# Row maxima of the attention scores: zero-padded query copies against 32-row tiles

**Profiler page.** How to read it: one execution, slowest core, us unless ns; L and a number is a source line. 1 busy time by engine, 2 the same in 40 slices (tenths; PEclk the granted TensorE clock), 3 DMA queues, 4 the chain that set the end, 5 groups by cost and what they waited for, 6 DMA issues and landing times.

```text
span 209.9 us, 3196 instructions; the slowest of 8 cores (207.2 to 210.7 us)
## 1 busy us (share of the span) xinstructions
PE 174.7 (83%) x1205; PEld 127.5 (61%) x1205; DVE 121.2 (58%) x234; ACT 95.1 (45%) x192; POOL 71.5 (34%) x61
## 2 busy tenths in 40 slices
PE   7281199889999979999983998599859987999994
PEld 2060145566666546667773995388547664599994
DVE  5189961788677760115489568700564763647572
ACT  2123069812455436773871266232523464455540
POOL 5199806880000220304539004980398000000000
PEclk9858569999999999999996599999988999999999
DMA  6920000561726784205999100000000000000001
GB/s 124 289 107 0 0 0 0 127 137 29 180 60 153 230 204 167 98 0 195 287 290 347 83 0 6 0 2 0 0 3 0 0 3 0 0 0 3 0 0 50
DMA packets 5726, 16.66 MB, mean 79 GB/s; under 512 B 1440, under 2 KB 2128, under 8 KB 4816
## 3 DMA queue, kind: packets, MB, share of 16 engines
q1 hardware_dynamic: 5104, 15.84, 26.7%
q10 hardware_dynamic: 576, 0.61, 1.0%
q0 software_dynamic: 32, 0.02, 0.1%
HBM read 11.47 MB, written 0.26 MB: 56 GB/s over the span
## 4 chain that ended last, share of the span: by engine, by line
PE 59%; DVE 20%; DMA 6%; ACT 5%; SPq 5%; issue 3%; POOL 0%; ACTq 0%; DVEq 0%; POOLq 0%
PE psum L1151 7%; DVE x_nat L667 6%; PE psum L1015 4%; PE psum L900 4%; PE psum L893 4%; DVE xh L733 4%; DMA vec<-in_vec 4%; PE psum L1032 4%; PE psum L895 4%; PE psum L894 4%; PE psum L927 3%; PE psum L1171 3%; PE psum L1178 3%; DVE state L764 3%; DMA q<-max_rows 2%
## 5 line engine op out<-in xcount | busy, mean ns | idle before, releaser
L499 ACT ACTIVATE prob<-psum 128x1024 f32<-128x1024 f32 (+7 forms) x32 | 20.3, 648 | 15.9 <-PE psum L1019 15.6
L900 PE MATMUL psum<-blank 128*128 128x512 bf16 x85 | 25.0, 426 | 1.2 <-DVE blank L652 1.2
L702 DVE CUSTOM_DVE_ANT_0 psum<-psum,causal 128x1024 f32<-128x1024 f32 x16 | 19.8, 1239 | 9.6 <-PE psum L973 9.5
L1151 PE MATMUL psum<-state,wx_step 128*128 128x128 f32 x128 | 20.0, 322 | 4.6 <-DVE state L764 4.1
L1151 PEld LDWEIGHTS psum<-state,wx_step 128*128 128x128 f32 x128 | 18.7, 231 | 5.9 <-DVE state L764 5.2
L392 POOL TENSOR_TENSOR wt_lo<-wt,wt_hi 128x1024 fp32r<-128x1024 f32 x8 | 18.9, 2358 | 0.6
L1015 PE MATMUL psum<-q,k 128*128 128x512 f32 (+7 forms) x64 | 17.0, 347 | 0.2 <-DMA q<-max_rows 0.2
L900 PEld LDWEIGHTS psum<-blank 128*128 128x128 bf16 x85 | 8.7, 107 | 10.2 <-issue 3.8
L1015 PEld LDWEIGHTS psum<-q,k 128*128 128x128 f32 x64 | 10.4, 188 | 7.2 <-issue 5.1
L1032 PE MATMUL psum<-prob,vq 128*32 128x256 f32 (+7 forms) x256 | 14.3, 298 | 0.1
L420 ACT ACT_TABLE_LOAD x10 | 12.8, 1283 | 2.8 <-issue 2.6
(11 more groups left out here) (158 smaller groups left out, 402.8 us busy)
## 6 DMA issues: line engine op xcount, KB each, us to landing
wt<-in_wt SPq DMA_DIRECT2D x4, 1024.0 KB, 17.0
k<-k_hi SPq DMA_DIRECT2D x16, 128.0 KB
w<-in_w SPq DMA_DIRECT2D x2, 1024.0 KB, 8.2
x_nat<-in_x_nat SPq DMA_DIRECT2D x2, 512.0 KB, 8.7
q<-q_hi SPq DMA_DIRECT2D x16, 64.0 KB
k<-k_lo SPq DMA_DIRECT2D x8, 128.0 KB
wx<-in_wx SPq DMA_DIRECT2D x1, 1024.0 KB, 6.0
wo<-in_wo SPq DMA_DIRECT2D x1, 768.0 KB, 7.3
```

Of the source, the lines that this page charges most:

```text
L499: act.activation(prob[:, s % 3, :, :, q0:T], scores_of(s, q0), ACT.Exp, scale=SCALE).then_inc(prob_ready, 1)
L702: dve.tensor_tensor_reduce(scores, scores, causal[:], 1.0, LOW, ALU.add, ALU.max, accum_out=row_max[:, qd, h, 1:2]).then_inc(upper_max, 1)
L900: pe.matmul(bank(at), blank[:, 0:P], blank[:], start=True, stop=True)
L1151: mm = pe.matmul(bank(2 + t)[:, m * P:(m + 1) * P], wx_step[:, k, m * P:(m + 1) * P], state[:, n % 2, t, k], start=False, stop=m == KT - 1 ...
```

**Old kernel.**

| | before |
|---|---|
| time, median of 3 runs | 212.89 us (212.68 to 215.21) |
| profiled execution: span of the slowest core on the page | 209.9 us |
| spans of the 8 cores in that execution | 207.2 to 210.7 us |
| mean granted TensorE clock per core | 0.927 to 0.935 |
| PE busy / VectorE / ScalarE / GpSimd | 174.7 / 121.2 / 95.1 / 71.5 us |
| search products, upper L973 / lower L988 (39 to 76 us, with the ends modelled) | 32 x 444 ns / 16 x 479 ns |
| maxima, upper L702 / lower L705, VectorE | 16 x 1239 ns / 16 x 722 ns |
| PE busy and clock, 39 to 58 us | 17.33 of 19 us, 1.00 |
| PE busy and clock, 58 to 76 us | 16.75 of 18 us, 1.00 |

**Reference program.**

```python
x = x + attn_layer(layernorm(x), ...)     # inside: LN, causal attention, 8 steps of a tanh recurrence, GELU FFN
x = x + cross_attention(layernorm(x), ctx)
x = x + tree_ffn(layernorm(x))            # 8 trees of 255 nodes
# the part that the change touches (16 heads of 16 features):
q, k, v = (xn @ qkv_w + qkv_b) split by head
scores = einsum('bhqd,bhkd->bhqk', q, k) / sqrt(16)
attn_w = softmax(where(causal, -inf, scores))
attn = einsum('bhqk,bhkd->bhqd', attn_w, v)
```

**Modification.** The padded copies `q_apart` go, with their clearing, their filling and the semaphore `q_parted`. The search multiplies the 32 rows of the head's pair in `q_hi` by the same 32 rows of `k_hi`. The upper products take the four heads of a quad in the order 0, 2, 1, 3, the lower ones in the order 2, 0, 3, 1, so that the upper and the lower product of one slot lie in different row groups; the maxima are written to the places of their heads.

```diff
@@ -126,7 +126,6 @@
         bq_apart = sb("bq_apart", [P, KT, 2], F32, s_attn)
         q_hi = sb("q_hi", [P, KT, 2, T], F32, s_attn)
         q_lo = sb("q_lo", [P, KT, 2, T], F32, s_attn)
-        q_apart = sb("q_apart", [P, KT, HT, T], F32R, s_attn)
         q2 = sb("q2", [P, QUADS * 2, 2, T], F32R, s_attn)
         causal = sb("causal", [P, SEQ], F32, s_attn)
         strip = sb("strip", [P, STRIP], F32, s_attn)
@@ -185,7 +184,6 @@
         blank_set, xn_more = sem("blank_set"), sem("xn_more")
         keys_one, values_one, xvalues_one = sem("keys_one"), sem("values_one"), sem("xvalues_one")
 
-        q_parted = sem("q_parted")
         upper_ps, lower_ps, upper_max, lower_max, max_turned, max_kept = [
             sem(n) for n in ("upper_ps", "lower_ps", "upper_max", "lower_max", "max_turned", "max_kept")]
         stack_in = [sem(f"stack_in{i}") for i in range(QUADS)]
@@ -245,6 +243,13 @@
                 at = 6 if s >= AFTER_SEARCH and s % 4 == 2 else 0
                 return psum[:, at:at + 2, 0:2 * (T - q0)].rearrange("p a (e n) -> p a e n", e=2)
             return bank(2)[:, 0:4 * (T - q0)].rearrange("p (a e n) -> p a e n", a=2, e=2)
+
+        UPPER_HEAD, LOWER_HEAD = (0, 2, 1, 3), (2, 0, 3, 1)
+
+        def rows_of_head(qd, h):
+
+            pair = 2 * qd + h // 2
+            return rows_of_pair(pair), pair // 4, h % 2
 
         def lower_bank(j):
 
@@ -331,7 +336,6 @@
         @block.gpsimd
         def _(pool):
             pool.dma_start(strip[:], a["strip"]).then_inc(strip_in, 16)
-            pool.memset(q_apart[:, 1].bitcast(F32), 0.0).then_inc(q_parted, 1)
             pool.wait_ge(strip_in, 16)
             pool.tensor_copy(strip_b[:], strip[:]).then_inc(masks_set, 1)
             pool.wait_ge(ident_in, 16)
@@ -359,14 +363,6 @@
                 at = slice(c * HALF, (c + 1) * HALF)
                 pool.wait_ge(k_whole, i + 1)
                 pool.tensor_tensor(k_lo[:, m, at], k_lo[:, m, at], k_hi[:, m, at], ALU.subtract).then_inc(k_low, 1)
-
-            pool.wait_ge(q_high, 4)
-            pool.wait_ge(k_low, 4)
-            for pair in range(3, HEADS // 2):
-                pool.wait_ge(q_parted, KT + pair)
-                at, m, h = rows_of_pair(pair), pair // 4, 2 * (pair % 4)
-                pool.tensor_copy(q_apart[at, m, h:h + 2], q_hi[at, m]).then_inc(q_parted, 1)
-            pool.wait_ge(q_parted, KT + HEADS // 2)
 
             pool.wait_ge(own_rs, 1)
             for t in range(NT):
@@ -420,13 +416,6 @@
                 act.activation(unused[:, column:column + 1], v_("eps"), function)
 
             load_table(ACT.Sqrt, 0)
-
-            def part_queries(pair):
-
-                act.wait_ge(q_high, 4)
-                act.wait_ge(q_parted, KT)
-                at, m, h = rows_of_pair(pair), pair // 4, 2 * (pair % 4)
-                act.activation(q_apart[at, m, h:h + 2], q_hi[at, m], ACT.Copy).then_inc(q_parted, 1)
 
             def deviations(c):
                 act.wait_ge(n1_mom, NT + 4 * c + 4)
@@ -473,9 +462,7 @@
             for e in range(2):
                 keep_queries(rounded(q_hi), e, q_high)
             deviations(1)
-            part_queries(0)
             scaled_keys(0)
-            part_queries(1)
             keep_queries(q_lo, 0, q_whole)
             keep_keys(0, rounded(k_hi), k_high)
             scaled_keys(1)
@@ -485,7 +472,6 @@
                 keep_keys(i, rounded(k_hi), k_high)
                 keep_keys(i, k_lo, k_whole)
             load_table(ACT.Exp, 1)
-            part_queries(2)
 
             def keep_maxima(qd):
                 act.wait_ge(max_turned, qd + 1)
@@ -650,7 +636,6 @@
         @block.vector
         def _(dve):
             dve.memset(blank[:], 0.0).then_inc(blank_set, 1)
-            dve.memset(q_apart[:, 0].bitcast(F32), 0.0).then_inc(q_parted, 1)
 
 
             def moments(n, x):
@@ -700,10 +685,10 @@
                 dve.wait_ge(upper_ps, j + 1)
                 scores = psum[:, 6:8, :].rearrange("p b n -> p (b n)")
                 dve.tensor_tensor_reduce(scores, scores, causal[:], 1.0, LOW, ALU.add, ALU.max,
-                                         accum_out=row_max[:, qd, h, 1:2]).then_inc(upper_max, 1)
+                                         accum_out=row_max[:, qd, UPPER_HEAD[h], 1:2]).then_inc(upper_max, 1)
                 dve.wait_ge(lower_ps, j + 1)
                 dve.tensor_tensor_reduce(bank(lower_bank(j)), bank(lower_bank(j)), causal[:, HALF:SEQ], 1.0, LOW, ALU.add, ALU.max,
-                                         accum_out=row_max[:, qd, h, 0:1]).then_inc(lower_max, 1)
+                                         accum_out=row_max[:, qd, LOWER_HEAD[h], 0:1]).then_inc(lower_max, 1)
 
 
             for m in range(KT):
@@ -965,12 +950,13 @@
 
                 qd, h = j // 4, j % 4
                 m = tile_of(qd)
-                pe.wait_ge(q_parted, KT + j // 2 + 1)
+                at, m, e = rows_of_head(qd, UPPER_HEAD[h])
+                pe.wait_ge(q_high, 4)
                 pe.wait_ge(k_high, 3 + m)
                 if j > 0:
                     pe.wait_ge(upper_max, j)
                 for c in range(2):
-                    mm = pe.matmul(bank(6 + c), q_apart[:, m, j % HT, P:T], rounded(k_hi[:, m, c * HALF:(c + 1) * HALF]),
+                    mm = pe.matmul(bank(6 + c), rounded(q_hi[at, m, e, P:T]), rounded(k_hi[at, m, c * HALF:(c + 1) * HALF]),
                                    start=True, stop=True)
                 mm.then_inc(upper_ps, 1)
 
@@ -985,7 +971,8 @@
                     pe.wait_ge(lower_max, j - 1)
                 if h == 1 and qd > 0:
                     pe.wait_ge(max_kept, qd)
-                pe.matmul(bank(lower_bank(j)), q_apart[:, m, j % HT, 0:P], rounded(k_hi[:, m, 0:HALF]), start=True, stop=True)\
+                at, m, e = rows_of_head(qd, LOWER_HEAD[h])
+                pe.matmul(bank(lower_bank(j)), rounded(q_hi[at, m, e, 0:P]), rounded(k_hi[at, m, 0:HALF]), start=True, stop=True)\
                     .then_inc(lower_ps, 1)
 
             def turn_maxima(qd):
```

**Effect.** The edit cost 2.8% of the run time.

The changed kernel is slower: the ratio to the kernel before is 1.028, 95% interval 1.021 to 1.036, with medians of 218.9 us against 214.1 us. The ratio leaves out the slow executions that occur with either kernel, in which the cores of one die show a lower clock; the medians are of all four runs of each. The forecast was 211.6 us.

A forecast was written before the change was run, and what follows sets the result against it. The prediction had PE waiting on ScalarE in the run-up and PE setting the search's pace behind head 8. From 212.9 us it took 0.5 for the dropped copy and 0.8 for overlap: 211.6 us, range 209.6 to 213.3.

The forecast's parts named there:

- The copy of queries on ScalarE stands ahead of the key projections, 0.5 us come back.: Run-up to the search: without the 0.61 us copy, activation and key projections start about 0.6 us earlier; 0.5 us arrives.
- A 32-row tile by itself changes nothing, since products and columns stay.: Search: product count and 512 columns stay, so the lower product holds PE for 0.23 us either way; nothing saved.
- Upper and lower product run side by side behind head 8, worth 0.8 us.: Search behind head 8: overlap in different row groups saves up to 0.23 us per slot, 1.2 to 1.4 us; 0.8 counted.
- Up to head 8 nothing is won.: Search up to head 8: other products stand between upper and lower product, so no overlap and no gain.
- The later stages shift as a block.: Stages after the search: they move earlier together, with no gain or loss of their own.
- The way to the other side, with a chance of 0.05: thin products let the clock fall in the search, 220 us.: Search: small tiles halve the clock, PE-bound stretch of some 15 us grows by half or more; slower by over 2%: 0.05.

**Why the prediction was wrong.**

The cause of the slowdown is the shape of the search's products, by two ways. First, changing TensorE's array between 32-row and full-height products costs time: 1.7 us in the search (39.3 against 37.6 us from first to last upper product). Second, with the 32-row products the granted clock fell from full to half around the end of the search on all eight cores, where before it fell on none; that stage, up to the output projection, took 24.2 against 21.3 us on the median core, and 6.4 us more on the slowest one, 2.2 us of which were a wait for a transfer. With 128-row products in their place and the copies still gone, both stages took what they took before (37.6 and 21.3 us).

- *The copy of queries on ScalarE stands ahead of the key projections, 0.5 us come back.* The key projections did start 0.51 us earlier on every core, but not all of it arrived: at the first change of shape, from the key projections to the search, 0.95 instead of 0.43 us lie between two weight loads, and VectorE's first maximum starts 0.2 us later behind the key projections than before. About 0.3 us reached it; with 128-row products the step of 0.43 us was back.
- *A 32-row tile by itself changes nothing, since products and columns stay.* This is the step that failed. It took the time that a product holds TensorE (0.23 us from the lower product to the next) as all that a product costs, and put the change between tile shapes at nothing. One row more or less tells it: with products of 65 rows the search took 37.7 us, with 64 rows 40.3 us. The Trainium skill says it in "TensorEngine Tiling (Array Packing)", section Tiling Modes: changing the tiling mode, not just the tile, drains TensorE. The traces agree that the change costs: from full-height products of zeros to the lower product behind them 0.46 us became 0.74 us in slot 4 (a slot is the search of one head).
- *Upper and lower product run side by side behind head 8, worth 0.8 us.* They do in five of the six slots from 9 to 14, starting within 0.01 us; with both in the same row group slots 9 to 15 took 0.9 us longer. The Trainium skill, "TensorE: Matmul & The Clock Gate", part 3, has products in different row groups start a few ns apart, which the trace bears out. But the changes of shape there cost more: slots 9 to 15 took 15.4 us against 15.1 before, above all slot 12, where the transpose of the maxima parts upper and lower product (3.13 against 2.66 us).
- *Up to head 8 nothing is won.* Time was lost there: 15.0 against 13.4 us in slots 4 to 9, where values, products of zeros or scores stand between the upper and the lower product, so that each slot goes out of the 32-row shape and back. Slots 1 to 3 hid it, since VectorE sets their pace (2.17 to 2.18 us in both).
- *The later stages shift as a block.* They did not, and this step failed too: the stage from the last upper product to the output projection grew by 2.9 us on the median core, since its work ran in part at half clock; only the stages from the output projection on kept their length (113.6 against 113.1 us).
- *The way to the other side, with a chance of 0.05: thin products let the clock fall in the search, 220 us.* The clock did fall, and this was given too small a chance. That 220 us lies near the measured 218.9 us is in part luck: it stood for some 7.5 us by half clock in the search, and what came was 1.7 us for changes of shape, which it did not hold, and 2.9 us of clock on the median core. The clock fell mostly behind the search, not in it: on six of eight cores the search ran at full clock, and on one of these the three stretches of 3 us from 75 to 84 us showed 0.78, 0.50 and 0.59 of full clock. In the search itself only two cores fell to half for a while, which cost them 1.7 us more. Five 128-row products of zeros in the 1.5 us wait of slot 15 held the clock on all eight cores and brought the ratio from 1.028 to 1.008. Neither the change of shape nor the overlap is needed for the fall: products of 65 rows run at the old pace, with the old 1.25 us wait and without overlap, and the clock fell around the end of the search on seven of eight cores. The Trainium skill, "TensorE: Matmul & The Clock Gate", part 1, ties the clock to how busy TensorE has been. By their records the two kernels are equally busy there, 1.75 us in 72 to 75 us where the clock held (before) and where it fell (65 rows); they differ in the height of the products.

The time of the launch is that of the slowest core, and the fall hits the cores differently, so the slowest shows more than the median one: 218.1 against 210.7 us of span, 214.1 against 209.1 us for the medians. The slowest core lost 1.7 us more in the search than most, and waited 2.18 us for the transfer of the maxima, which no other core did; why that transfer came late there stays open.

**What to carry to other kernels.**

Before packing a product into a small row tile, count how often the instruction order changes between tile shapes: steps over such a change were 0.1 to 0.5 us longer here, so small tiles pay where they stand next to each other and not where full-height work stands between. The zero rows of the padded products cost no time here (the search took 37.6 us with them and 39.3 us without), and with them the clock stayed full. Where thin products are followed by a wait, look at the granted clock of the stretch behind it; here five full-height products of zeros in the wait held it.

**What the runs showed of the hardware.**

- The cost of small tiles sets in between 65 and 64 rows: 37.7 against 40.3 us for the same 48 search products and the same neighbours.
- The granted clock went with the height of the products, not with how many rows held data. With padded 128-row products, 112 of whose query rows are zero, all eight cores kept full clock through the search and the wait; with 65-row products, about half of whose query rows are zero, seven of eight did not (half from 75 to 84 us on core 3).
- A lower product, third in program order behind two upper ones of another row group, started with the first of them (73.15 and 73.14 us), and the second upper one 0.33 us later. In "TensorE: Matmul & The Clock Gate", part 3, the Trainium skill has matmuls start strictly in program order; in these records they did not.
